# A graph kernel's edge gathers signalled in four parts instead of one

### Which function is being tuned?

```python
def _gcn_conv(x, W, b, src, dst, dinv, n):
    h = x @ W
    norm = dinv[src] * dinv[dst]
    msg = h[src] * norm[:, None]
    out = jax.ops.segment_sum(msg, dst, num_segments=n)
    return out + b
...
for i in range(N_LAYERS):            # the last network, three layers
    msg = x[src] * edge_atten
    agg = jax.ops.segment_sum(msg, dst, num_segments=n)
    h = agg + x
    ...
```

### Which lines change?

The 14 gathers of a slot no longer count up one semaphore. They are cut into parts of 7, 4, 2 and 1 tiles, each with a semaphore of its own, for each of the four slot buffers. VectorE waits for a part, multiplies it by its weights (phases 6 to 8), and adds its tiles to the chain, and then waits for the next part. The gathers, the adds, the store and everything behind them are as before.

```diff
+PARTS = [7, 4, 2, 1]
+PART_OF = [q for q, n in enumerate(PARTS) for _ in range(n)]
...
-        rows_in = [sem("rows_in%d" % s) for s in range(S)]
+
+        rows_in = [[sem("rows_in%d_%d" % (s, q)) for q in range(len(PARTS))] for s in range(S)]
...
                                 in_offset=bass.IndirectOffsetOnAxis(ap=idx[:, s, u:u + 1], axis=0),
-                            ).then_inc(rows_in[s], 16)
+                            ).then_inc(rows_in[s][PART_OF[u]], 16)
...
                 with v.Fori(0, TURNS) as i:
-                    step.enter(i, S * (U + 1 + weighted))
+                    step.enter(i, S * (U + 1 + weighted * len(PARTS)))
                     for s in range(S):
                         n = (i + TURNS * k) * S + s
-                        v.wait_ge(rows_in[s], (i + TURNS * k) * (16 * U) + 16 * U)
-                        v.sem_inc(v_go, 1)
-                        if weighted:
-                            fresh = rows[:, s].rearrange("p (u f) -> p u f", f=F)
-                            weight = edge_w[:, bass.ds((i * S + s) * U, U)].unsqueeze(2).to_broadcast([P, U, F])
-                            step.up(tt(fresh, fresh, weight, ALU.mult))
                         for u in range(U):
+                            q = PART_OF[u]
+                            if u == 0 or PART_OF[u - 1] != q:
+                                n_in = PARTS[q]
+                                v.wait_ge(rows_in[s][q], (i + TURNS * k) * (16 * n_in) + 16 * n_in)
+                                v.sem_inc(v_go, 1)
+                                if weighted:
+                                    fresh = rows[:, s, u * F:(u + n_in) * F].rearrange("p (u f) -> p u f", f=F)
+                                    weight = edge_w[:, bass.ds((i * S + s) * U + u, n_in)].unsqueeze(2).to_broadcast([P, n_in, F])
+                                    step.up(tt(fresh, fresh, weight, ALU.mult))
                             before = rows[:, s, (u - 1) * F:u * F] if u else rows[:, (s - 1) % S, (U - 1) * F:U * F]
                             settle()
```

More of the change, by code:

```diff
@@ L47 @@
 BN_EPS = 1e-5
+assert sum(PARTS) == U
 assert BN_PARTS * BN_LEN == N and BN_LEN <= 512
```

### Where does the old version spend its time?

One profiled execution on the slowest core, in us unless ns is written; L12 is line 12 of the kernel. 1 busy time (PEld: TensorE's weight loads), 2 busy tenths in 40 slices (PEclk: granted clock), 3 DMA queues, 4 the chain that ended last, 5 costly groups with the idle time before them and its releaser, 6 DMA issues.

```text
span 25746.3 us, 137603 instructions
## 1 busy us (share of the span) xinstructions
PE 2067.1 (8%) x10124; PEld 1661.7 (6%) x10124; DVE 8895.5 (35%) x27437; ACT 930.6 (4%) x1379; POOL 18891.5 (73%) x18343
## 2 busy tenths in 40 slices
PE   2000100000100021111111200010010000001001
PEld 2000100000100021111111200010010000001001
DVE  7444222222222245555555422222233323332333
ACT  0000000000000011111111000000000000000000
POOL 2777777777777778888888567777767776776775
PEclk9999999999999975555555555555555555555555
DMA  3111222222222234444444412212212211221221
GB/s 112 48 48 48 67 77 79 70 77 79 66 53 52 51 94 100 100 99 100 100 98 100 134 52 52 52 49 52 52 47 53 52 48 50 52 53 45 53 52 42
DMA packets 1143022, 1743.22 MB, mean 68 GB/s; under 512 B 390041, under 2 KB 609059, under 8 KB 1142800
## 3 DMA queue, kind: packets, MB, share of 16 engines
q0 software_dynamic: 763520, 710.75, 16.2%
q1 hardware_dynamic: 379456, 1032.02, 11.0%
HBM read 868.05 MB, written 876.33 MB: 68 GB/s over the span
## 4 chain that ended last, share of the span: by engine, by line
POOL 67%; issue 26%; DVE 3%; PE 2%; DMA 1%; POOLq 1%; DVEq 0%; ACT 0%; SPq 0%; ACTq 0%
POOL rows L462 52%; POOL by_src L511 9%; POOL rows L497 4%; POOL agg L486 2%; DVE big L1061 1%; DMA agg<-partial,nidx 1%; PE ps_out L725 0%; PE ps_out L689 0%; PE ps_main L677 0%; PE ps_main L791 0%; DVE rows L1482 0%; PE ps_main L748 0%; DVE stats L1302 0%; PE ps_main L749 0%; DVE rows L1173 0%
## 5 line engine op out<-in xcount | busy, mean ns | idle before, releaser
L462 POOL DMA_INDIRECT rows<-table,idx x14112 | 13589.1, 963 | 5100.9 <-issue 5100.9
L1173 DVE SCALAR_TENSOR_TENSOR rows<-rows,mask_g 128x64 f32<-128x64 f32 x14112 | 4021.2, 285 | 9300.7 <-DMA rows<-table,idx 7311.0
L511 POOL DMA_INDIRECT by_src<-big,add_idx x1568 | 2554.7, 1629 | 489.7 <-issue 477.1
L497 POOL DMA_INDIRECT rows<-table_s,idx x1568 | 1667.8, 1064 | 478.0 <-issue 477.7
L1168 DVE TENSOR_TENSOR rows<-rows,edge_w 128x896 f32<-128x896 f32 x336 | 367.0, 1092 | 3361.2 <-DMA rows<-table,idx 3361.2
L654 PE MATMUL ps_last<-rows,chain 128*128 128x64 f32 x18 | 6.2, 447 | 16057.1 <-DVEq L1177 16057.1
L767 PE MATMUL ps_main<-big,own 128*128 128x128 f32 x3136 | 726.8, 426 | 4440.7 <-ACT big L909 4440.7
L486 POOL DMA_INDIRECT agg<-partial,nidx x882 | 866.2, 982 | 289.4 <-issue 246.4
L654 PEld LDWEIGHTS ps_last<-rows,chain 128*128 128x128 f32 x18 | 4.6, 314 | 16058.6 <-DVEq L1177 16058.6
L767 PEld LDWEIGHTS ps_main<-big,own 128*128 128x128 f32 x3136 | 679.0, 328 | 4488.6 <-issue 4488.6
L1061 DVE TENSOR_TENSOR big<-iota_h,big 128x1792 bf16<-128x1792 bf16 x448 | 779.1, 1799 | 14.4 <-PEq L628 0.5
(11 more groups left out here) (185 smaller groups left out, 4666.4 us busy)
## 6 DMA issues: line engine op xcount, KB each, us to landing
partial<-rows SPq DMA_DIRECT2D x1008, 448.0 KB, 2.5
rows<-table,idx POOLq DMA_INDIRECT x14112, 2.4
fill_t<-zeros SPq DMA_DIRECT2D x224, 448.0 KB, 3.3
big<-sorted_src_row SPq DMA_DIRECT2D x196, 512.0 KB, 4.7
big<-fill_t SPq DMA_DIRECT2D x196, 512.0 KB, 5.5
partial<-own SPq DMA_DIRECT2D x196, 512.0 KB, 2.8
by_src<-zeros SPq DMA_DIRECT2D x112, 448.0 KB, 4.6
big<-by_src SPq DMA_DIRECT2D x112, 448.0 KB, 6.2
```

Source lines behind the costliest of these rows:

```text
L462: pool.indirect_dma_start(out=rows[:, s, u * F:(u + 1) * F], out_offset=None, in_=table, in_offset=bass.IndirectOffsetOnAxis(ap=idx[:, s, ...
L497: pool.indirect_dma_start(out=rows_s[:, h, u * H:(u + 1) * H], out_offset=None, in_=table_s, in_offset=bass.IndirectOffsetOnAxis(ap=idx1[: ...
L511: pool.indirect_dma_start(out=by_src[u], out_offset=bass.IndirectOffsetOnAxis(ap=add_idx[:, h, u:u + 1], axis=0), in_=merged[:, h, u * H:( ...
L1173: step.up(nc.vector.scalar_tensor_tensor(rows[:, s, u * F:(u + 1) * F], before, mask_g[:, s, u:u + 1], rows[:, s, u * F:(u + 1) * F], ALU. ...
```

### What were the times without the change?

| | |
|---|---|
| time, median of 3 (lowest to highest) | 25731.87 us (25730.45 to 25736.48) |
| the profiled execution's own time | 25748.17 us |
| its span in the profile | 25746.3 us |
| busy: POOL (GpSimd) | 18891.5 us (73%) |
| busy: DVE (VectorE) | 8895.5 us (35%) |
| busy: PE (TensorE matmul) | 2067.1 us (8%) |
| busy: ACT (ScalarE) | 930.6 us (4%) |
| chain that ended last | POOL 67%, issue 26%, DVE 3%, PE 2% |
| mean DMA rate over the span | 68 GB/s |

### Faster or slower?

Run time stayed within half a per cent, down by 0.48%.

The changed kernel took 25600.98 us (25597.75 to 25617.78), the kernel before beside it 25731.87 us: a ratio of 0.9952 with a 95% interval of 0.9937 to 0.9966. The medians are 131 us apart; 25700 us was forecast with a range of 25635 to 25760. The profiled execution after has a span of 25596.2 us. On a second chip the same two kernels took 25642.75 and 25714.88 us, a ratio of 0.9971 (0.9961 to 0.9982), 72 us faster.

The account below looks back on a forecast made before the run. GpSimd's gathers, 1.32 us each, were taken to set the pace in the nine phases. A gain of 52 us at phase ends against some 20 us weighted loss in phase 0 led to 25700 us, range 25635 to 25760.

Parts of the forecast that it names:

- the phase ends: Nine phase ends each lose 13 chain steps, 5.6 us, and three also 0.6 us of multiplication: 52 us gained.
- phase 0: One-hot pairs start just ahead of a gather, 67 us lost, or just behind, about 45 gained; weighted, some 20 us loss.
- a shorter or earlier sum inside a phase is off the path: In slots inside the nine phases VectorE waits for gathers, so summing sooner there was given no gain.
- these 0.04 us: Rival: chain steps beside gathers slow four of 14 by 0.04 us in unlucky slots, 70 us more, about 25815 us.

### Why was the prediction wrong?

**The main cause of the outcome: the change gains 53 us at the phase ends and, about as much, 48 us in the gathers inside the phases.** The gathers that run beside a chain of adds were stretched, and shorter chains stretch fewer. Set against the trace of the kernel before, the traces divide each measured gain into three terms:

| kernel | phase ends | stretched gathers, phases 1 to 8 | hold-up by one-hot pairs, phase 0 | sum | measured |
|---|---|---|---|---|---|
| changed | -53 | -48 | -6 | -107 | -131 |
| changed, second chip | -54 | -54 | +34 | -74 | -72 |
| changed, pairs 0.19 us later | -53 | -53 | -38 | -144 | -146 |
| parts at the phase ends only | -53 | -12 | +21 | -44 | -51 |
| parts everywhere but at the phase ends | +1 | -57 | +39 | -17 | -14 |
| before, slower chain step | +24 | -82 | +22 | -36 | -40 |
| before, no chain inside a phase | 0 | -82 | +30 | -52 | -59 |

(us; the second term is the time above 944 ns of gathers between 965 and 1100 ns, the third that above 944 ns of those over 1100 ns in phase 0, where VectorE runs two one-hot operations per slot beside the gathers. The measured column has medians.) Six of the seven close within 8 us. The row of the second chip does so in part by luck: the execution traced there was 28 us faster than the median, and its edge network, the untouched stage after phase 3, took 28 us less than in the trace of before. The table also leaves out the stretched gathers of phase 0, which cost 13 us in before, 6 us in the changed kernel and 0 to 5 us in the other traces; with them these six rows are off by up to 12 us.

In the first row 24 us stay over. The two traces themselves are 150 us apart, and between them the rest is found: 7 us are those stretched gathers of phase 0, which belong to the change; the gathers that are not stretched took 2 ns less each, 22 us, as they do in the kernel before without its chain, and the edge network took 16 us less. How much of these two is in the medians, 131 us apart, is not settled; the kernel before took 25732 us there, against 25718 and 25715 us beside the other runs.

**Right: the phase ends.** The prediction let 13 of a chain's 14 steps, and most of a multiplication, go from each of nine phase ends, 52 us. The traces show 53 us, and with parts at the phase ends alone the kernel gained 51 us, beside which its other two terms nearly cancel (12 us gained, 21 lost).

**Wrong, the step that failed: that a shorter or earlier sum inside a phase is off the path.** VectorE does wait for the gathers in every slot, but its chain also acts back on GpSimd, which sets the pace. A 0.285 us chain step that starts some 100 to 150 ns ahead of a gather's start stretches the gather by about 43 ns. A stretched gather with its gap lasts 1.295 us, three steps, so the next one meets the chain at the same point, and so on until the chain ends. Before, this held 1877 gathers of phases 1 to 8, 83 us. With the 14 steps left out inside a phase 27 were left; with the same steps spaced 0.62 instead of 0.43 us the kernel before gained 40 us, although its VectorE was slower. Chains of 7, 4, 2 and 1 steps let go after one or two gathers: 840 stretched, 48 us gained. How often a chain is caught at all differs from trace to trace, so the 48 us are the figure of these two traces: over phases 1 to 8 stretched gathers cost 83 and 71 us in the two traces with the full chain at its own spacing, and 27 to 36 us in the four with short ones. The prediction knew these 0.04 us, but only as a risk that the change might bring, 70 us to the other side; it did not charge them to the kernel before, in whose page the gathers' mean of 963 ns already held them.

**Half right: phase 0.** The prediction had each slot's pair of one-hot operations start near a gather's start, with 0.6 us more a slot if just ahead of it and 0.4 us less if just behind. Both prices were nearly right: 2.06 and 0.95 us against 1.36 us in before, though the edge lies some 45 ns ahead of the start and not at it. But the prediction let one of the two happen and leaned to the loss, 20 us weighted. In the traced execution 36 pairs fell ahead of that edge and 75 behind, which came to a gain of 6 us; in the one traced on a second chip the same code lost 34 us. Two semaphore increments, 0.19 us, moved all pairs behind the edge: the hold-up fell from 185 to 113 us there, and the median by 73 us. So this term belongs in the range, not in the sum: it alone spans 113 to 190 us over the traces.

Of the 99 us between forecast and result, the stretched gathers of phases 1 to 8 are 48 and those of phase 0 are 7, the one-hot pairs are 26 (a gain of 6 for a loss of 20), and the other 18 are what stays open above.

The Trainium skill's page "SBUF — State Buffer", section "Who interferes with whom", says that a VectorE instruction with two SBUF inputs contends with a GpSimd instruction that reads SBUF, and that issue order decides which of the two is blocked. The one-hot pairs, whose inputs lie in SBUF as the gathers' indices do, agree in the main: behind a gather's start they leave it at 0.94 us, 0.09 us ahead of it they hold it to 2.75 us; but a pair up to 40 ns ahead still lets the gather go. The chain steps have two SBUF inputs as well, but stretch gathers by 43 ns only and only at one point; whether that is the same contention no run here shows.

### What carries over to other kernels?

An engine that waits for the pacing engine can still slow it: before its work is called free, compare the pacing instructions that run beside it with those that run beside nothing. Where two engines' periods are near a whole ratio, a small delay can lock them together for as long as the longer burst lasts, so short bursts, or another spacing, can be worth as much as less work: here the wider spacing of the same steps and leaving the steps out both took 82 us off the stretched gathers. And where a start falls within 0.1 us of an edge that doubles a hold-up, put it clearly on the cheap side; otherwise the sum is open: 113 to 190 us over the traces here.

### What was not expected of the hardware?

- A gather is stretched by chain steps only at one point of their common period: of 2018 gathers of phases 1 to 8 with a step starting 100 to 150 ns ahead of their start, 93% are above 965 ns in before; of 105 with one 50 to 100 ns ahead 4%, and of 553 with one 150 to 200 ns ahead none.
- Two semaphore increments ahead of a chain step lengthen its period by 0.19 us (0.43 to 0.62 us), 0.09 us each.
- The same code differs by 42 us between two chips by its medians, and by 46 us between eight executions on the second. The hold-up by the one-hot pairs is 145 us in the one trace and 185 us in the other, whose executions are only 17 us apart, as the edge network took 12 us less in the slower one.
- Four multiplications of 448, 256, 128 and 64 columns take 1.57 us together (526.5 us / 336), where one of 896 takes 1.09 us.
